# Layer 0's second expert weights as four neighbouring source lines per partition, and the first expert weights taken every fourth column

## What was changed

Hidden unit `h` of an expert used to be unit `h % 128` of chunk `h // 128`; it becomes unit `h // 4` of chunk `h % 4`. W2's partition `p` then holds the four consecutive source rows `4p` to `4p+3` (2 KB in one piece) where it held rows `p`, `p+128`, `p+256`, `p+384` (four pieces of 512 bytes). W1 and the first bias still land as they did, and their chunk `k` is read as every fourth column from column `k`.

```diff
-  eng.dma_start(w2b[:, slot_, :, :], a["L0_ffn_W2"][bass.ds(e, 1)].rearrange("e (k p) n -> p (e k) n", p=P)).then_inc(ld_w2[slot_], 16)
+  eng.dma_start(w2b[:, slot_, :, :], a["L0_ffn_W2"][bass.ds(e, 1)].rearrange("e (p k) n -> p (e k) n", k=HC)).then_inc(ld_w2[slot_], 16)
...
   for k in range(HC):
-      mm = eng.matmul(ps[:, 7, k * P:k * P + P], b1rows[:, k * P:k * P + P], bhotT[:, :], start=True, stop=True)
+      mm = eng.matmul(ps[:, 7, k * P:k * P + P], b1rows[:, k::HC], bhotT[:, :], start=True, stop=True)
...
   for k in range(HC):
-      mm = eng.matmul(ps[:, (2 if k < 2 else 6) + u, k * P:k * P + P], w1b[:, slot_, k * P:k * P + P], xTb[:, u, :], start=True, stop=True)
+      mm = eng.matmul(ps[:, (2 if k < 2 else 6) + u, k * P:k * P + P], w1b[:, slot_, k::HC], xTb[:, u, :], start=True, stop=True)
```

## What the kernel has to compute

```python
gate_scores = x @ Wg + bg
top1 = jnp.argmax(gate_scores, axis=-1)
onehot = jax.nn.one_hot(top1, Wg.shape[-1], dtype=x.dtype)
h = jax.nn.relu(jnp.einsum('btd,edh->beth', x, W1) + b1[None, :, None, :])   # W1: (8, 128, 512)
y = jnp.einsum('beth,ehd->betd', h, W2) + b2[None, :, None, :]               # W2: (8, 512, 128)
out = jnp.einsum('betd,bte->btd', y, onehot)
```

## Baseline

| what | value |
|---|---|
| time, median of 3 (lowest to highest) | 429.91 us (429.86 to 432.61) |
| the profiled execution's own time | 430.75 us |
| its span in the trace | 428.5 us |
| TensorE busy with matmuls (PE) | 335.9 us, 78% of the span |
| VectorE, ScalarE, GpSimd busy | 277.4, 158.8, 100.8 us |
| chain that ended last, share of TensorE | 71% |
| of it the lines of `up` (L990) and `down` (L1000) | 5% and 4% |
| expert loads of layer 0 | 46 of 256 KB, median 4.2 us from issue to landing |

### Its profile

The page is one execution under the profiler, slowest core; times in us unless marked ns, Lnnn a source line. Parts: engine busy times, 40 slices in busy tenths (PEclk is TensorE's granted clock), DMA queues, the critical chain, the costliest instruction groups (busy, mean ns, idle before and its releaser), DMA issues.

```text
span 428.5 us, 7326 instructions
## 1 busy us (share of the span) xinstructions
PE 335.9 (78%) x2205; PEld 278.0 (65%) x2205; DVE 277.4 (65%) x912; ACT 158.8 (37%) x316; POOL 100.8 (24%) x140
## 2 busy tenths in 40 slices
PE   1997369483006999923999999985989999999995
PEld 1966268272006999912589444344968999999995
DVE  4645566835903666659767944459883678778767
ACT  3526433360011222234773234332550543453450
POOL 7050000003871555570160322340000000000000
PEclk9999559855555999985799999997578999999999
DMA  7950000001613999731000000000000000000002
GB/s 265 264 58 1 0 2 0 0 2 36 203 49 79 276 290 317 242 110 31 2 0 2 2 0 2 2 1 25 2 1 2 25 27 12 24 24 13 24 0 99
DMA packets 33875, 26.93 MB, mean 63 GB/s; under 512 B 3603, under 2 KB 29121, under 8 KB 33721
## 3 DMA queue, kind: packets, MB, share of 16 engines
q1 hardware_dynamic: 28852, 21.61, 17.9%
q10 hardware_dynamic: 3748, 2.44, 2.1%
q0 software_dynamic: 1248, 2.57, 1.7%
HBM read 21.47 MB, written 5.13 MB: 62 GB/s over the span
## 4 chain that ended last, share of the span: by engine, by line
PE 71%; DVE 13%; POOL 6%; DMA 4%; issue 3%; ACT 2%; ACTq 0%; DVEq 0%; POOLq 0%; SPq 0%
PE ps L1175 11%; PE ps L1166 10%; PE ps L1091 7%; POOL xsort L772 5%; PE ps L990 5%; PE ps L1000 4%; PE ps L1033 3%; DVE stats L1230 2%; DVE x L1571 2%; PE ps L866 2%; PE ps L937 2%; PE ps L949 2%; PE ps L1080 2%; DMA wmod<-L_wmod 2%; PE ps L931 2%
## 5 line engine op out<-in xcount | busy, mean ns | idle before, releaser
L1571 DVE SCALAR_TENSOR_TENSOR x<-ps,cw,x 128x128 f32<-128x128 f32 x240 | 63.4, 343 | 16.5 <-PE ps L1175 16.5
L732 ACT ACTIVATE space_b<-ps,ebs 128x512 f32<-128x512 f32 x64 | 42.9, 688 | 61.0 <-PE ps L1166 60.8
L1175 PEld LDWEIGHTS ps<-ew2g,space_b 128*128 128x128 f32 x480 | 55.7, 192 | 1.1
L1175 PE MATMUL ps<-ew2g,space_b 128*128 128x128 f32 x480 | 55.8, 275 | 0.0
L1166 PE MATMUL ps<-space_r 128*128 128x512 f32 x192 | 50.4, 415 | 0.0
L1166 PEld LDWEIGHTS ps<-space_r 128*128 128x128 f32 x192 | 36.9, 199 | 7.6
L772 POOL DMA_INDIRECT xsort<-z_id,slot x16 | 21.9, 1368 | 77.8 <-DVE slot L1353 73.3
L826 POOL TENSOR_TENSOR ew2g<-ew,gate 128x128 f32<-128x128 f32 x16 | 7.3, 457 | 124.4 <-PE ps L1175 76.3
L949 PE MATMUL ps<-tab,z_id 128*128 128x128 f32 x48 | 12.6, 415 | 26.1 <-ACT z_id L578 21.1
L1481 DVE TENSOR_TENSOR space_d<-ps,wmod 128x512 f32<-128x512 f32 x32 | 20.5, 685 | 18.5 <-PE ps L1091 18.5
L645 ACT ACTIVATE space_d<-ps,b1b 128x128 f32<-128x128 f32 x46 | 14.4, 364 | 47.6 <-PE ps L990 47.6
(11 more groups left out here) (289 smaller groups left out, 635.2 us busy)
## 6 DMA issues: line engine op xcount, KB each, us to landing
space_c<-L_ffn_W SPq DMA_DIRECT2D x46, 256.0 KB, 4.2
ew<-L_ffn_eW SPq DMA_DIRECT2D x30, 64.0 KB, 1.8
tab<-table SPq DMA_DIRECT2D x1, 1873.5 KB, 10.2
xsort<-space_e SPq DMA_DIRECT2D x1, 1483.5 KB, 12.9
xb<-xsort ACTq DMA_DIRECT2D x23, 64.5 KB, 3.5
x<-L_attn_hidden_states SPq DMA_DIRECT2D x2, 512.0 KB, 5.0
z_id<-ytok SPq DMA_DIRECT2D x4, 256.0 KB, 4.0
out<-x SPq DMA_DIRECT2D x4, 256.0 KB, 2.3
```

Source lines behind the costliest of these rows:

```text
L732: eng.activation(hid[:, u, 512 * b:512 * b + 512], ps[:, b, :], ACT.Relu, bias=ebs[:, u:u + 1]).then_inc(hid_ok, 1)
L1175: mm = eng.matmul(ps[:, 4 + b, (j % 4) * P:(j % 4 + 1) * P], hid[:, u, j * P:j * P + P], ew2g[:, u, :], start=True, stop=True)
L1571: r = eng.scalar_tensor_tensor(out=x[:, j, :], in0=ps[:, 4 + b, (j % 4) * P:(j % 4 + 1) * P], scalar=w, in1=x[:, j, :], op0=ALU.mult, op1= ...
```

## A guess before measuring

TensorE was taken to bound the expert blocks. W1's stepped loads, 184 x 0.105 = 19.3 us, or 17.6 without the first two blocks, were taken as 18.5: 429.9 + 18.5 = 448.4 us, range 438 to 452.

## Timing with the edit

Change in run time: +4.6%.

With the change the kernel takes 450.93 us (median of 4 runs, 450.39 to 451.63), beside 431.17 us for the kernel before in the same session (median of 4). The ratio is 1.046, with a 95% interval of 1.042 to 1.0499: slower by 19.8 us.

What follows compares the result with a forecast made beforehand.

Steps and rivals of the forecast that it cites:

- TensorE bounds the blocks, the transfers do not: Expert blocks: TensorE busy throughout, 2.12 us a block; no load stands in the chain, so W2's larger pieces count 0 us.
- The price was borrowed from another line: W1's weight loads in the expert blocks: 0.105 us more per instruction, taken from the kernel's existing weight load stepping 64 bytes.
- The first two blocks are cheaper: First two expert blocks, at half clock: the step may cost less; without their 16 instructions 17.6 us, not 19.3.
- The other side, that 16 bytes are read at full speed: Expert blocks' up: stays at 0.111 us an instruction, nothing on the chain changes, about 429.7 us; chance within 1% 0.16.

## Looking back

### Why the prediction came out as it did

The forecast was 448.4 us in a range of 438 to 452. The measured time was 450.93 us, near the upper end and 19.8 us above the kernel before. The main cause is the one that was argued: with a step of four float32 elements, a load of W1's chunk into TensorE takes 329 ns where a contiguous one takes 192, and TensorE has no idle time in the expert blocks in which to hide it, so a block takes 3.09 us in place of 2.12. With the stepped read of W1 alone (and of the first bias), and W2 loaded as before, the kernel took 450.6 us, ratio 1.0457 (1.0436 to 1.0477).

**TensorE bounds the blocks, the transfers do not: held.** Before, a block was 2.12 us of back-to-back matmuls beside a DMA share of 0.95 to 0.99. Loading W2 in the new form alone cut the packets of the queue that loads the weights from 9222 to 3960 in 30 us, and a load landed after 3.9 us in place of 4.2; the time was 430.57 us, ratio 0.9986 (0.9971 to 1.0001). The forecast counted 0 us for it. Here a busy DMA share was no sign that anyone waited for it.

**The price was borrowed from another line: held, but too low.** The forecast took the price from the kernel's other stepped weight load, whose step is 64 bytes: 0.216 us from one instruction to the next against 0.111, so 0.105 more. That term was mis-sized. In the expert blocks, with 16 bytes, the instructions follow each other every 0.234 us, 0.123 more, so that a block grew by 0.97 us where 8 x 0.105 = 0.84 were forecast. The difference is one of the step and not of the place: put at the other line, where no transfer runs, a step of 4 elements gave 330 ns a load (seven loads that start from 69.7 to 71.1 us, some 0.23 us apart), and the 16 of the kernel before gave 312.

**The first two blocks are cheaper: held.** The forecast gave a sum with them, 19.3 us, and one without, 17.6, and took a time between. From 132.9 to 136.6 us, where they lie, the clock was granted at 0.50 in the kernel before and 0.54 after. The 16 weight loads of these blocks had a median of 333 ns before and 329 after, and their eight instructions of up took 2.23 us in place of 2.08 in the first block and 1.74 in place of 1.71 in the second: at half clock there was almost nothing to lose. So 21 blocks of 0.97 us count, 20.4 us. In the traces the last weight load of up starts 19.5 us later than before (201.3 against 181.8); of the 0.9 us between the two figures the first down makes up some 0.5, as it took 1.38 us before and 0.89 after. With the borrowed price the right sum was thus the one without these blocks, 17.6 us; that 18.5 came nearer to the measured 19.8 is luck, as the middle between the two sums made up for a part of the price that was too low.

**The other side, that 16 bytes are read at full speed: fell.** It had a chance of about one in six, as no row told the two steps apart. The run with steps 1, 2, 3 and 4 in one kernel did: 192, 196, 261 and 330 ns. The Trainium skill, SBUF — State Buffer, section Door 1: The DMA port swizzle, says that SBUF has 16-byte lines and that at least two accesses must hit a line to absorb the latency. The trace agrees with that: two float32 elements a line cost 4 ns, one a line costs 138. The same paragraph goes on: "So how far you can stride for free depends on dtype: 4 fp32, 8 bf16, 16 int8." Read as a step of four float32, that does not agree with the 330 ns measured here, and the measurement decides. A step of two was nearly free; a step of three cost half of what a step of four cost.

**How far the cause is shown.** That the cost is the stepped weight load, with or without transfers, and that it sets in between a step of 2 and one of 3, is shown by runs. That it goes by 16-byte lines is argued from the durations: 128 elements touch 64 lines at step 2, 96 at step 3 and 128 at step 4, and the loads take 4, 69 and 138 ns more than a contiguous one, 65 to 69 ns for each 32 lines beyond 64. Steps of 8 and 16 touch 128 lines as well and took 335 and 312; why 16 took less than 4 stays open. No run changed the alignment or the element's type.

### What to carry to other kernels

Choose a layout by who reads it on the path that ends last. Here the transfers, for which nobody waited, were given longer pieces, and TensorE, which had no idle time, was given the step. Before a step is put on a stationary operand, look for another instruction in the trace that already reads with one, and take its price as a first estimate only, since the step's size matters in either direction: beside a contiguous load, a step of 16 elements cost 120 ns a load, a step of 4 cost 138 and a step of 2 cost 4. Where longer pieces are wanted all the same, a step of two float32 elements (with pieces of 1 KB here) cost 0.3% where a step of four cost 4.6%.

### What was not expected of the hardware

The largest step was not the slowest: 16 elements took 312 ns a load, less than 4 (330) or 8 (335), all with the clock granted in full. If each new 16-byte line is what costs, 16 should be no worse than 4, but also no better; that stays open.

At half clock the step cost little. The first bias's eight matmuls (8 partitions), duration ns min/median/max, before and then after, where the second reads every fourth column:

```profile
L974 PEld LDWEIGHTS ps<-bhotT,b1rows x8: 280/328/328, 103.8 to 105.2; 8*128 8x128 f32 x8
L974 PE MATMUL ps<-bhotT,b1rows x8: 416/416/574, 103.8 to 105.4; 8*128 8x128 f32 x8
```

```profile
L974 PEld LDWEIGHTS ps<-bhotT,b1rows x8: 304/324/324, 103.6 to 105.2; 8*128 8x128 f32 x8
L974 PE MATMUL ps<-bhotT,b1rows x8: 436/436/598, 103.6 to 105.4; 8*128 8x128 f32 x8
```

The granted clock was 0.50 there, and the eight together took 2.23 us in place of 2.07. A stepped load takes about the same time at either clock (324 ns here, 329 in the expert blocks with 128 partitions), while a contiguous one falls from 328 to 192 ns with the full clock: by these durations the stepped load gains nothing from the faster clock.

And W2's half of the loads in pieces of four times the size, 57% fewer packets on their queue, took only 0.06 off the DMA share.
